# Graph attention with residual norm: the tail's att, z and exp laid out by half and head

**Trace summary.** One profiled execution on the slowest core, in us unless ns is written; L12 is line 12 of the kernel. 1 busy time (PEld: TensorE's weight loads), 2 busy tenths in 40 slices (PEclk: granted clock), 3 DMA queues, 4 the chain that ended last, 5 costly groups with the idle time before them and its releaser, 6 DMA issues.

```text
span 426.5 us, 13443 instructions; the slowest of 8 cores (423.1 to 426.5 us)
## 1 busy us (share of the span) xinstructions
PE 406.4 (95%) x5594; PEld 331.0 (78%) x5594; DVE 399.4 (94%) x613; ACT 363.1 (85%) x591; POOL 42.9 (10%) x50
## 2 busy tenths in 40 slices
PE   7899999999999999999999999999999999999960
PEld 2355444444444499999999999999999999999960
DVE  2869999899998899999999999999999999999995
ACT  3755655687878599999999999999999999999963
POOL 1000000000000000030050040031022013015002
PEclk9999999999999999999999999999999999999995
DMA  7846999999998261400361301401311311200004
GB/s 190 263 176 193 290 306 333 280 334 321 326 321 288 80 168 29 89 15 14 90 140 38 88 4 27 90 2 29 54 37 27 67 25 27 53 2 4 2 2 152
DMA packets 48017, 53.04 MB, mean 124 GB/s; under 512 B 33184, under 2 KB 33232, under 8 KB 47952
## 3 DMA queue, kind: packets, MB, share of 16 engines
q1 hardware_dynamic: 47952, 52.14, 42.7%
HBM read 44.14 MB, written 7.99 MB: 122 GB/s over the span
## 4 chain that ended last, share of the span: by engine, by line
ACT 56%; PE 21%; DVE 7%; issue 4%; POOL 0%; DVEq 0%; ACTq 0%
ACT w_hl L527 26%; ACT sign L527 25%; PE psum L1072 20%; ACT ring L538 5%; DVE vn L692 1%; PE psum L1057 1%; DVE vn L823 1%; DVE big L686 1%; DVE vn L832 1%; PE psum L1059 1%; DVE ring L657 0%; DVE adj_more L765 0%; DVE stats L840 0%; DVE work L809 0%; ACT vn L546 0%
## 5 line engine op out<-in xcount | busy, mean ns | idle before, releaser
L1132 PE MATMUL psum<-ring,pos 128*128 128x130 f16 x2304 | 162.9, 219 | 1.0 <-DVE neg L738 1.0
L1132 PE MATMUL psum<-vn,neg 128*128 128x130 f16 x2304 | 161.8, 220 | 0.0
L1132 PEld LDWEIGHTS psum<-ring,pos 128*128 128x128 fp8e4 x2304 | 139.3, 97 | 1.8 <-issue 1.7
L1132 PEld LDWEIGHTS psum<-vn,neg 128*128 128x128 fp8e4 x2304 | 138.2, 98 | 0.0
L527 ACT ACTIVATE sign<-s_b,s2p 128x768 int8<-128x768 f32 x159 | 137.8, 922 | 0.1
L1072 PE MATMUL psum<-w_hl,ring 128*128 128x512 f16 x564 | 129.0, 379 | 3.1 <-DVE w_hl L911 2.3
L527 ACT ACTIVATE w_hl<-s_b,s2p 128x768 int8<-128x768 f32 x140 | 118.2, 923 | 0.0
L1072 PEld LDWEIGHTS psum<-w_hl,ring 128*128 128x128 f16 x564 | 51.7, 97 | 61.1 <-ACT w_hl L578 3.2
L725 DVE SCALAR_TENSOR_TENSOR pos<-sign,near 128x768 uint32<-128x768 uint32 x50 | 47.4, 949 | 2.0 <-ACT sign L527 2.0
L474 ACT ACTIVATE ring<-vn 128x512 f16<-128x512 f32 x48 | 29.8, 623 | 19.8 <-PE psum L1072 10.7
L507 ACT ACTIVATE vn<-big 128x520 f16<-128x520 f32 x48 | 30.9, 644 | 16.4 <-DVE big L686 15.9
(11 more groups left out here) (106 smaller groups left out, 253.9 us busy)
## 6 DMA issues: line engine op xcount, KB each, us to landing
vn<-in_x_c SPq DMA_DIRECT2D x24, 512.0 KB, 8.2
work<-in_adj_t SPq DMA_DIRECT2D x20, 384.0 KB, 7.1
adj_more<-in_adj_t SPq DMA_DIRECT2D x18, 384.0 KB, 8.2
weighed_rows<-big SPq DMA_DIRECT2D x24, 260.0 KB, 7.9
big<-weighed_rows SPq DMA_DIRECT2D x16, 260.0 KB, 5.3
s_b<-in_adj_t SPq DMA_DIRECT2D x10, 384.0 KB, 7.9
s_b<-s_rows SPq DMA_DIRECT2D x8, 384.0 KB, 4.2
big<-weighed_rows SPq DMA_DIRECT2D x16, 130.0 KB, 2.9
```

The lines of the kernel that those rows point to most:

```text
L1132: last = nc.tensor.matmul(acc_of(h, j, side), mask[:, s % RING, t, j * P:(j + 1) * P].bitcast(f8), values, start=first and j == rows[0], s ...
```

**Timings so far.**

| What | Value |
| --- | --- |
| Median of 3 runs | 427.57 us (426.64 to 427.73) |
| The profiled execution's own time | 428.31 us |
| Its span, slowest core | 426.5 us (all cores 423.1 to 426.5 us) |
| Busy: PE, DVE, ACT, POOL | 95%, 94%, 85%, 10% |
| VectorE in 412.0 to 417.0 us | 4.86 of 5.00 us |
| TensorE's last product of masks ends | about 412.5 us |
| The chain that ended last, 404.7 to 423.3 us | nearly all VectorE |

**Computes.**

```python
def _layernorm(x, axis=-1, eps=1e-5):
    m = jnp.mean(x, axis=axis, keepdims=True)
    v = jnp.var(x, axis=axis, keepdims=True)
    return (x - m) / jnp.sqrt(v + eps)
# x (6144, 512) f32, adj (6144, 6144) int32, W (8, 512, 64), a1 and a2 (8, 64)
h = jnp.einsum('ni,hif->hnf', x, W)
s1 = jnp.einsum('hnf,hf->hn', h, a1)
s2 = jnp.einsum('hnf,hf->hn', h, a2)
scores = jax.nn.leaky_relu(s1[:, :, None] + s2[:, None, :], negative_slope=0.2)
scores = jnp.where(adj[None] > 0, scores, -9e15)
att = jax.nn.softmax(scores, axis=-1)
out = jnp.einsum('hnm,hmf->hnf', att, h)
out = jnp.transpose(out, (1, 0, 2)).reshape(N, 512)
y = _layernorm(x + jax.nn.elu(out), axis=-1)
```

**Modification.** Before, the place of row tile j and head h in `att`, `z` and `ey` was number j * 8 + h. Now it is ordered by half, then head, then row tile of the half, so that a range of heads of one half is one strided view, (3 * heads) places of 64. A pass over a group of heads is one instruction, where it was one for each row tile (five heads) or one for each head (heads 5 and 6). The groups are heads 0 to 5 and heads 6 and 7, where they were 0 to 4, 5 and 6, and 7 by itself. GpSimd makes head 6's att after the first half's `z` of heads 0 to 5, with its own `den` and `rden` apart from head 7's. ScalarE takes the last of the first half's squares after the last exp. VectorE makes all three rows of `y` of the second half, and the checks stand after its statistics.

```diff
@@
             wa_prod = flat[:, w_at + KT * D + 2 * D:x_at].rearrange("p (s a c) -> p s a c", s=KT, a=2)
 
             places = flat.rearrange("p (m h f) -> p m h f", h=H, f=F1)
-            att, z, ey = (places[:, :, i, 0:F].rearrange("p (j h) f -> p j h f", j=J) for i in range(3))
+            ATT, Z, EY = range(3)
+
+            def heads_of(what, half, heads):
+
+                first = half * (J // 2) * H
+                return places[:, first + heads.start * (J // 2):first + heads.stop * (J // 2), what, 0:F]
+
+            def head_of(what, h):
+
+                return places[:, :, what, 0:F].rearrange("p (b g j) f -> p b g j f", b=2, g=H)[:, :, h]
+
+            def row_of(what, j):
+
+                first = j // (J // 2) * (J // 2) * H + j % (J // 2)
+                return places[:, first:first + (H - 1) * (J // 2) + 1:J // 2, what, 0:F]
+
             last_total = places[:, 0:J, 3, :]
             y = near[:].rearrange("p m n -> p (m n)").bitcast(f32)[:, 0:J * D].rearrange("p (j c) -> p j c", j=J)
 
...
@@
             shift_ready, y_ready, y_ready_act = sem("shift_ready"), sem("y_ready"), sem("y_ready_act")
             checked, fail_ready, fails_counted = sem("checked"), sem("fail_ready"), sem("fails_counted")
             half_summed, last_joined, last_den, last_rden = sem("half_summed"), sem("last_joined"), sem("last_den"), sem("last_rden")
-            last_att, last_min, last_exp, last_pos, last_z = sem("last_att"), sem("last_min"), sem("last_exp"), sem("last_pos"), sem("last_z")
+            last_att = sem("last_att")
+
+            def exps_to(half, heads):
+
+                return (2 if heads == LATE else 0) + half + 1
 
             ROW_HALVES = (range(0, J // 2), range(J // 2, J))
             AT = tuple(slice(tiles[0], tiles[-1] + 1) for tiles in ROW_HALVES)
             LAST = STEPS - RING
             hints = {}
-            EARLY, LATE = slice(0, H - 3), slice(H - 3, H - 1)
-            ACT_Y = (ROW_HALVES[0], ROW_HALVES[1][2:])
+            EARLY, LATE = slice(0, H - 2), slice(H - 2, H)
+            SQUARES_FIRST = 2
+            STORE_ORDER = (0, 1, 3, 2, 4, 5)
+            assert sorted(STORE_ORDER) == list(range(J))
             S1_GROUPS = -(-J // G)
             S1_AT = S1_GROUPS * G + 6
 
...
@@
...
                hints["sp"] = sp.mark_branch_hint_location()
-                for j in range(J):
-                    if j in ACT_Y[j // (J // 2)]:
-                        sp.wait_ge(y_ready_act, j + 1 if j < J // 2 else J // 2 + 1)
+                for j in STORE_ORDER:
+                    if j in ROW_HALVES[0]:
+                        sp.wait_ge(y_ready_act, j + 1)
                     else:
                         sp.wait_ge(y_ready, j - J // 2 + 1)
                     sp.dma_start(out[j * P:(j + 1) * P, :], y[:, j]).then_inc(y_stored, 16)
...
@@
 
                 def take_att(h):
 
-                    nc.gpsimd.tensor_tensor(att[:, :, h, :], sums[:, h % 2, :, F1:F1 + F], sums[:, h % 2, :, 0:F],
-                                            ALU.add).then_inc(att_joined, 1)
+                    total = sums[:, h % 2].rearrange("p (b j) c -> p b j c", b=2)
+                    nc.gpsimd.tensor_tensor(head_of(ATT, h), total[:, :, :, F1:F1 + F], total[:, :, :, 0:F], ALU.add).then_inc(att_joined, 1)
                     pool.wait_ge(rden_ready, h + 1)
                     pool.wait_ge(att_joined, h + 1)
-                    nc.gpsimd.tensor_tensor(att[:, :, h, :], att[:, :, h, :],
-                                            rden[:][:, :, None].broadcast_to([P, J, F]), ALU.mult).then_inc(att_ready, 1)
+                    nc.gpsimd.tensor_tensor(head_of(ATT, h), head_of(ATT, h),
+                                            rden[:].rearrange("p (b j) -> p b j", b=2)[:, :, :, None].broadcast_to([P, 2, J // 2, F]),
+                                            ALU.mult).then_inc(att_ready, 1)
 
 
                 pool.wait_ge(s2_max_ready, 1)
...
@@
                         pool.wait_ge(masks_ready, (h + 1) * GROUPS + GATHER_AT + 1)
                         take_att(h - 1)
                     divide(h)
+                pool.wait_ge(early_z, 1)
                 take_att(H - 2)
                 hints["pool"] = pool.mark_branch_hint_location()
                 pool.wait_ge(squares_summed, J // 2)
...
@@
 
                 def take_exp(half, heads):
 
-                    done = 2 * half + (heads == LATE) + 1
-                    act.wait_ge(att_ready, heads.stop)
-                    nc.scalar.activation(ey[:, AT[half], heads, :], att[:, AT[half], heads, :], ACT.Relu, scale=-1.0).then_inc(min_ready, 1)
+                    done = exps_to(half, heads)
+                    if heads == EARLY:
+                        act.wait_ge(att_ready, EARLY.stop)
+                    else:
+                        act.wait_ge(att_ready, H - 1)
+                        act.wait_ge(last_att, half + 1)
+                    nc.scalar.activation(heads_of(EY, half, heads), heads_of(ATT, half, heads), ACT.Relu, scale=-1.0).then_inc(min_ready, 1)
                     act.wait_ge(min_ready, done)
-                    nc.scalar.activation(ey[:, AT[half], heads, :], ey[:, AT[half], heads, :], ACT.Exp, scale=-1.0).then_inc(exp_ready, 1)
-
-                def last_take_exp(half):
-                    act.wait_ge(last_att, half + 1)
-                    nc.scalar.activation(ey[:, AT[half], H - 1, :], att[:, AT[half], H - 1, :], ACT.Relu, scale=-1.0).then_inc(last_min, 1)
-                    act.wait_ge(last_min, half + 1)
-                    nc.scalar.activation(ey[:, AT[half], H - 1, :], ey[:, AT[half], H - 1, :], ACT.Exp, scale=-1.0).then_inc(last_exp, 1)
+                    nc.scalar.activation(heads_of(EY, half, heads), heads_of(EY, half, heads), ACT.Exp, scale=-1.0).then_inc(exp_ready, 1)
 
                 def first_stats():
 
                     act.wait_ge(early_z, 1)
                     act.wait_ge(late_z, 1)
-                    act.wait_ge(last_z, 1)
                     for j in ROW_HALVES[0]:
-                        nc.scalar.activation(y[:, j, :].rearrange("p (h f) -> p h f", f=F), z[:, j], ACT.Identity,
+                        nc.scalar.activation(y[:, j, :].rearrange("p (h f) -> p h f", f=F), row_of(Z, j), ACT.Identity,
                                              accum_out=z_sum[:, j:j + 1]).then_inc(z_summed, 1)
                     act.wait_ge(z_summed, J // 2)
                     nc.scalar.mul(mean_neg[:], z_sum[:], -1.0 / D).then_inc(mean_ready, 1)
                     act.wait_ge(mean_ready, 1)
+
+                def take_squares(rows):
+
+                    for j in rows:
+                        nc.scalar.activation(y[:, j, :].rearrange("p (h f) -> p h f", f=F), row_of(Z, j), ACT.Square,
+                                             bias=mean_neg[:, j:j + 1], accum_out=squares[:, j:j + 1]).then_inc(squares_summed, 1)
+
+                def first_y():
+
+                    act.wait_ge(first_shift, 1)
                     for j in ROW_HALVES[0]:
-                        nc.scalar.activation(y[:, j, :].rearrange("p (h f) -> p h f", f=F), z[:, j], ACT.Square,
-                                             bias=mean_neg[:, j:j + 1], accum_out=squares[:, j:j + 1]).then_inc(squares_summed, 1)
-
-                def last_y(half):
-
-                    act.wait_ge((first_shift, shift_ready)[half], 1)
-                    for j in ACT_Y[half]:
-                        nc.scalar.activation(y[:, j, :].rearrange("p (h f) -> p h f", f=F), z[:, j], ACT.Identity,
+                        nc.scalar.activation(y[:, j, :].rearrange("p (h f) -> p h f", f=F), row_of(Z, j), ACT.Identity,
                                              bias=shift[:, j:j + 1], scale=rstd[:, j:j + 1]).then_inc(y_ready_act, 1)
 
                 for k in range(KT):
...
@@
                         high_pos(batch_of((s + 3) // UPS))
                     if s + AHEAD < STEPS:
                         signs(s + AHEAD)
-                for half in range(2):
-                    take_exp(half, EARLY)
-                    take_exp(half, LATE)
-                last_take_exp(0)
+                take_exp(0, EARLY)
+                take_exp(1, EARLY)
+                take_exp(0, LATE)
                 first_stats()
+                take_squares(ROW_HALVES[0][:SQUARES_FIRST])
                 hints["act"] = act.mark_branch_hint_location()
-                last_take_exp(1)
-                last_y(0)
-                last_y(1)
+                take_exp(1, LATE)
+                take_squares(ROW_HALVES[0][SQUARES_FIRST:])
+                first_y()
 
             @block.vector
             def _(dve):
...
@@
                                             psum[:, acc_bank(h, half, 1), 0:wide].rearrange("p (j c) -> p j c", j=J // 2),
                                             sums[:, h % 2, at, :], ALU.add).then_inc(acc_read, 1)
 
-                def parts_of(half, heads):
-
```

(79 more changed lines are left out.)

**Forecast.** VectorE, and behind it the six stores, was taken to bound the end; the last row of y came near 422.0 against 422.5, the stores took most back, a few tenths either way: 427.4 us, range 426.0 to 428.7.

**Outcome.** The edit cost 0.81% of the run time.

The kernel after takes 430.57 us (median of 9 runs, 430.27 at the least), the kernel before 427.39 us (10 runs, 426.47 at the least). The ratio is 1.0081, 95% interval 1.007 to 1.0091: slower by 0.8%, about 3.5 us.

What follows compares the result with a forecast made beforehand.

Steps and rivals of the forecast that it cites:

- VectorE bounds the tail, and behind it the stores: From 404 us to the end VectorE is never idle for long; it, and behind it the six stores, bound the end.
- TensorE doesn't bound the tail: At the end of the kernel: TensorE's products are over at 412.5 us, so it doesn't bound the end.
- The stores take the saving back: At the end: later first y and six stores back to back take most of VectorE's saving; net a few tenths either way.
- the first y was put 1.4 us later: First row of y: near 420.5 instead of 419.1 us, its squares and GpSimd's chain (1.5 us) following the late exps.
- the six stores were taken to end 4.2 us after their start: End stores: 1.57 MB at about 380 GB/s, 4.2 us, from about 421.3 to 425.5; before, last bytes at about 425.2.
- the sum: VectorE's savings and costs, then the stores' delay: a few tenths either way, inside the spread of measured times.
- The merged passes save 2.0 us: VectorE's elementwise passes in the tail: 1.7 us per half instead of 2.2, four passes saving about 2.0 us.
- The prediction's own sum: VectorE's tail: passes save 2.0 us, third y row costs 0.5, att 0.4; last row near 422.0 against 422.5.
- the 0.6 us of checks that moved: VectorE's tail: the checks, 0.6 us, move behind the second half's statistics.
- GpSimd's att in the tail costs 0.4 us: Head 6's att moves from mask loop to tail; estimated 0.4 us there, having stretched a loop mask from 0.95 to 1.75.
- The strongest other side: Late first store and GpSimd's collision with VectorE's SBUF work (0.8 us per mask) cost in full: 429.0 us; slower 0.13.

**Why the prediction was wrong.**

The prediction was 427.4 us with a range of 426.0 to 428.7 and called the change most likely within 0.3%; it came out at 430.57 us, 0.81% slower. Main cause: the third square of the first half was moved behind the late exps on ScalarE. The first row of y waits for it, and comes 2.05 us later in the tail (16.60 us against 14.55, counted from VectorE's first pass of the tail); 1.50 of this came back with the square alone, the rest is from GpSimd's att of head 6, which is now in the tail. So the six stores become one burst that ends later and is still in flight when the engines' instruction fetches come at the end. With that square alone moved in the kernel before, cores at full clock went from 424.0 to 427.65 us; with it alone put back in the kernel after, the kernel took 428.05 us, 1.0028 of before instead of 1.0081.

- *VectorE bounds the tail, and behind it the stores.* Right in the main, and the second half of that sentence is the case: counted in the tail, the flag, the last work of a compute engine, is written 0.26 us later than before (19.78 against 19.52), and the span ends 3.5 us later (25.71 against 22.24). That TensorE doesn't bound the tail was no longer quite so: with the shorter passes VectorE waits 0.41 us for it before head 7's first gather.
- *The stores take the saving back.* Right in direction, mis-sized twice, and these are the steps that failed. First, the first y was put 1.4 us later; it is 2.05. The square's own share was sized well (1.50), but the 0.66 us of GpSimd's att delay the first y as well, and the prediction charged them to the last row alone. Second, the six stores were taken to end 4.2 us after their start, by bytes and rate, at about 425.5 us. 90% of their packets do, but the last end at 4.9 to 6.9 us, and on five of eight cores past 5.5. The metric is the slowest of eight cores, so the longest burst sets it, not the mean. The last store lands at 25.2 us of the tail (median of the cores), where it was 21.7; 23.8 is left when the fetches are held back, so about 2.1 us are the later burst and 1.4 the fetches.
- *What the sum left out* is the end's instruction fetches, 8 KB three times and 16 KB once. They could be seen before: behind the bulk of the stores the transfers went on at 144, 55, 61 and 55 GB/s. The prediction took 425.2 us for the last bytes, but the last packet of y ended at 425.6 and the rest were fetches. They start 5.2 to 5.7 us after the first packet of y before, when the stores are almost through, and 3.6 to 4.4 us after it now. With the flag, and so the fetches, held back until the stores had landed, no burst was over 5.7 us. Four cores of one execution with head 6's att back in the mask loop all wrote the flag at the same point: fetches 3.4 and 3.9 us into the stores went with bursts of 6.9 and 6.2 us, fetches at 4.4 and 4.5 with 4.9 and 5.0. But in the kernel after 4.3 us went with 4.9 on one core and with 6.7 on another, so the start of the fetches is not all that decides. The Trainium skill, Runtime: NRT & Kernel Launch, section on instruction fetch mechanics, says that the sequencer fetches its instructions through a DMA queue of its own and that a taken branch out of the fetched pages forces a fetch. The trace agrees: the fetches come after the flag on which all engines branch, 2.1 to 2.9 us behind its write on the eight cores, and moved with it when the flag was moved.
- *The merged passes save 2.0 us.* Too much. A piece of 1152 elements takes 1.35 us, not 1.2, one of 384 0.56, not 0.5; by these a pass takes 1.91 us instead of 2.2, and four save about 1.2. With head 6's att back in the loop the second gather starts 1.31 us earlier (10.17 against 11.48 us of the tail), partly because head 6's second half and a row of statistics moved behind it. Of this 0.5 us is left at the last row, since the stretch from head 7's att to the end of the last pass now spans exps and passes of two heads and takes 1.84 us instead of 1.27, and VectorE writes a third row of y (1.46 us for three where two took 0.99). The prediction's own sum doesn't close either: minus 2.0, plus 0.5, plus 0.4 is minus 1.1 us, and it wrote 422.0 against 422.5, which comes out only if the 0.6 us of checks that moved count as a cost.
- *GpSimd's att in the tail costs 0.4 us.* It is 0.66: the join of head 7's first half takes 1.02 us instead of 0.36, while the gathers that read PSUM beside it keep their 0.57. So the last row comes 0.26 us later than before (18.98 against 18.72), not 0.5 earlier. With the square early, putting this att back too took the kernel from 428.05 to 426.95 us. The Trainium skill, SBUF — State Buffer, section on the two separate sides, says that a VectorE instruction with two SBUF inputs and a GpSimd one that reads SBUF take a shared pair of ports by exclusive lock. The trace agrees: the join reads SBUF twice and is stretched, the gather beside GpSimd's first operation has one input in PSUM and is not.
- *The strongest other side* was named right, a late first store with GpSimd's collision, at 429.0 us; it lacked the stragglers, and slower had too small a chance, 0.13.

With the square and the att both put back the kernel took 426.95 us against 427.0 of before, so these two make the whole loss, and the merged passes win nothing that reaches the end.

What stays open: which DMA engines serve the fetches isn't in the trace; why some cores are hit by them and others with the same start are not; what is left of stragglers when the end's fetches are out of the way (bursts of 4.8 to 5.7 us); and what it costs that row 3 is now stored ahead of row 2, which makes a finished row of ScalarE wait about 1 us for its store when the square is early. No run puts that order back.

**What to carry to other kernels.**

When the last thing a kernel does is to store, the time of the first store matters as much as that of the last row: count the output's bytes over the rate back from the end, and keep short work that gates the first row ahead of work that doesn't. Branches at the end bring instruction fetches, which can fall into the last stores and draw them out, so see in the trace where they fall, and look at the last packet of the slowest core, not at the mean rate. A saving on the busiest engine is worth only what it moves of the last wait.

**What the runs showed of the hardware.**

- Four instruction fetches of together 40 KB that fall into the last 1.57 MB of stores drew them out: the stores of the eight cores took 4.9 to 6.9 us (median 6.0), and 4.8 to 5.7 us (median 5.1) with the fetches held back behind them. The fetches' own packets took 0.3 to 1.9 us each over all runs, and 2 KB packets of y took up to 0.72 us in such a burst where 0.085 is the median.
- Counted from the tail's first instruction, the last row of y is done at 18.97 to 19.00 us on all eight cores of the kernel after, while their spans end at 24.1 to 26.2: the spread is all in the transfers.
- The collision with GpSimd follows the operands: 0.36 to 1.02 us for a join with two SBUF inputs, 0.95 to 1.76 us for the byte mask, 1.23 to 1.86 us for a scaled product of two SBUF tensors, nothing for a gather from PSUM.
